# Graph attention on one core: two matrix products of an edge tile, cut into shorter ones

## The chip, the cores and the metric

The kernel runs on one core of a Trainium2 chip. Its engines work side by side and meet at semaphores: TensorE (PE for its products, PEld for the loads of their stationary operand), VectorE (DVE), ScalarE (ACT), GpSimd (POOL) and SyncE (SP, which issues most transfers). Each engine takes its instructions in the order in which they are written. The metric is the time of one execution in microseconds (us); lower is better.

## The reference, cut to what matters

For 400,000 edges, sorted by their target node, and 12,500 nodes, the reference computes an attention layer:

```
h = relu(layernorm(x));  msg_src = h @ w_src + b_src;  msg_dst = h @ w_dst
message = msg_src[src] + msg_dst[dst]                  # one row of 128 per edge
rad_w   = silu(silu(edge_attr_32 @ w1 + b1) @ w2 + b2) @ w3 + b3
message = (message * edge_weight * rad_w) @ w_sep + b_sep
alpha, value = 8 heads x (16, 16) of message
score = einsum(smooth_leaky_relu(alpha), alpha_dot)    # 8 scores per edge
att   = softmax of score over the edges of one target
out   = x + segment_sum(value * att, dst) @ w_proj + b_proj
```

The change touches two of these products: the last one of the radial network (`silu(...) @ w3`), and the scores.

## The kernel before, in words

After stages that look whether the edges come sorted (they do), transform the nodes and lay out tables, the main stage runs over 832 tiles of 512 edges (`NTILE`, `TE`). A tile consists of two items of 256 edges (`CE`). All that concerns an edge stands along the free axis, with channels on the 128 partitions. `stream` writes the program out in full, tile after tile, in groups of 16 (`G`); the order on every engine is the order in which `step(g, j)` calls its parts.

On TensorE one step for tile t does, in this order: the transposes of the gathered source rows into `xT_ps`; the radial network's first layer of tile t+1 (`z1`); the aggregation of tile t-28 (`aggregate`, into the upper columns of the two `rad_ps` banks); in every fourth step the scores of four finished tiles (`scores`); in some steps small products for the softmax; the product with `wa` into `a_ps`; the second layer of tile t+1 (`z2`); the product with `wv` into `v_ps`; the third radial layer of tile t+1 (`radial`, into the lower 256 columns of the two `rad_ps` banks); and the target's part of tile t+1 (`dst_part`, into `xT_ps`). Except for `dst_part` and the transposes these products are plain f32, for which the profile shows two instructions, each with its own weight load, per product that the code writes.

The radial product has a contraction of only 64 rows. Item 0 of the tile lies on partitions 0 to 63 of `h2`, item 1 on 64 to 127, and `w3` holds the same 64 rows twice. So the two items' products take the two row halves of the array (`tile_position=(FC * i, 0)`). The scores have only 32 output rows per tile, so the four tiles' products take the four column quarters of the array (`tile_position=(0, 32 * a)`) and write four partition quarters of the one bank `sc_ps`. A small product ahead of the main stage (L845, the scores' bias) also runs in column quarters, but there all four products of a quarter, eight instructions, are written before those of the next.

Around the radial product goes a loop through three engines: `a_ps` is read by ScalarE (`sil`), which then makes `h2` of the next tile; TensorE makes `rad_ps` from it; VectorE scales it into `rads` (L1096) and, with `xT_ps`, into `msgT` (L1140); and TensorE makes the next `a_ps` from `msgT`. In between, TensorE works on the other parts of the step.

Of the kernel before, what the change touches and what calls it, by code (L numbers as in the profile page):

```python
# [4 lines left out]
P = 128  # L5
N, E, C = 12500, 400000, 128
RAD, FC = 32, 64
H, AH = 8, 16
NB = -(-N // P)
CE = 2 * P  # L10
# [25 lines left out]
def need(eng, sem, count):  # L36

    if isinstance(count, int) and count <= 0:
        return
    eng.wait_ge(sem, count)  # L40
# [22 lines left out]
def gnn_kernel(nc, x, src, dst, edge_attr, edge_weight, w_src, b_src, w_dst, fc_w1, fc_b1, fc_w2, fc_b2,  # L63
# [6 lines left out]
    def sb(name, shape, dt=f32):  # L70
        return ctx.enter_context(nc.sbuf_tensor(name, shape, dt))
# [32 lines left out]
    with ctx:  # L104
# [11 lines left out]
        w3 = sb("w3", [P, C])  # L116
# [3 lines left out]
        adot = sb("adot", [P, 4, 32])  # L120
# [15 lines left out]
        sc_ps = ctx.enter_context(nc.psum_tensor("sc_ps", [P, 512], f32))  # L136
        misc_ps = ctx.enter_context(nc.psum_tensor("misc_ps", [P, 512], f32))
        rad_ps = ctx.enter_context(nc.psum_tensor("rad_ps", [P, 2, 512], f32))
# [10 lines left out]
        with ExitStack() as part, nc.Block() as block:  # L149
            def tb(name, shape, dt=f32):  # L150
                return part.enter_context(nc.sbuf_tensor(name, shape, dt))
# [699 lines left out]
        with ExitStack() as part, nc.Block() as block:  # L851
# [15 lines left out]
            h2 = tb("h2", [P, 2, CE])  # L867
            rads = tb("rads", [P, 2, TE])
            msgT = tb("msgT", [P, 2, TE])
            sil = tb("sil", [P, 8, TE])  # L870
# [350 lines left out]
            def _(pe):  # L1221
# [13 lines left out]
                def radial(g, j):  # L1235
                    t = G * g + j
                    pe.wait_ge(s_h2, t + 1)
                    need(pe, s_rads, t)
                    need(pe, s_run, 2 * (t - LAG))
                    for i in range(2):  # L1240
                        rows = slice(FC * i, FC * (i + 1))
                        last = pe.matmul(rad_ps[:, i, 0:CE], lhsT=w3[rows, :], rhs=h2[rows, j % 2], start=True, stop=True,  # L1242
                                         tile_position=(FC * i, 0))
                    last.then_inc(s_rad, 1)

                def dst_part(g, j):
# [25 lines left out]
                def scores(g, w):  # L1272

                    pe.wait_ge(s_al, G * g + 4 * w + 4)
                    if w == 0:
                        need(pe, s_soft, KS * (g - 1) + 1)
                    for a in range(4):
                        last = pe.matmul(sc_ps[32 * a:32 * a + 32, :], lhsT=adot[:, w], rhs=sil[:, (4 * w + a) % 8], start=(w == 0), stop=(w == 3),
                                         tile_position=(0, 32 * a), skip_group_check=True)
                    last.then_inc(s_sc, 1)  # L1280

                def soft(n, j):
# [19 lines left out]
                def step(g, j):  # L1302
# [14 lines left out]
                    if j % 4 == 0 and there(t - 1):  # L1317
                        scores(g if j else g - 1, j // 4 - 1 if j else 3)
                    if group(g - 1):
                        soft(g - 1, j)  # L1320
                    if there(t):
                        pe.wait_ge(s_msg, t + 1)
                        need(pe, s_al, t)
                        pe.matmul(a_ps[:, :], lhsT=wa[:, :], rhs=msgT[:, q], start=True, stop=True).then_inc(s_a, 1)  # L1324
                        if there(t + 1):
                            z2(*later(g, j, 1))
                        need(pe, s_vout, t)
                        for s in range(SUB):
                            last = pe.matmul(v_ps[:, s * P:(s + 1) * P], lhsT=msgT[:, q, s * P:(s + 1) * P], rhs=wv[:, :], start=True, stop=True)  # L1329
                        last.then_inc(s_v, 1)  # L1330
                        if there(t + 1):
                            radial(*later(g, j, 1))
                            dst_part(*later(g, j, 1))
                z1(0, 0)
                z2(0, 0)
                radial(0, 0)
                dst_part(0, 0)
                stream(pe, step)
# [173 lines left out]
```

## Time and profile before

| | |
|---|---|
| time, median of 3 runs | 6324.65 us (6295.19 to 6353.01) |
| the profiled execution's own time | 6325.95 us, its span 6324.2 us |
| main stage, all tiles under way | 465 to 6100 us of the span |
| TensorE's granted clock, mean of the span | 0.943 of full speed |

The span runs from the first to the last instruction of the program in the profiled execution. Durations below are of that one execution. Busy time of PE is the union of its products' records, whose ends are modelled; starts are better than ends for reckoning how long a piece of work holds the array.

### The profile page before, as it was taken

To read this page: it belongs to the slowest core of one execution; us is meant where nothing else is said; L and a number is where in the kernel's file an instruction comes from. 1 tells how busy PE (TensorE), PEld (TensorE's weight loads), DVE (VectorE), ACT (ScalarE), POOL (GpSimd) and SP (SyncE) were. 2 spreads that over 40 slices of the span, in tenths; PEclk is the share of its full clock that TensorE was granted. 3 is DMA by queue.
4 is the path that set the end of the run, shared out by engine and by line. 5 is a ranking of instruction groups with operands and counts; after the bars stand their busy time and mean duration, and the time that the engine had idled before them with its cause. 6 is when DMAs were issued, how large, how long until landed. Compare 5 with 4: busy or idle time off the path is not lost. (4 is left out here: it accounts for less than half of the span.)

```text
span 6324.2 us, 116650 instructions
## 1 busy us (share of the span) xinstructions
PE 5357.7 (85%) x33185; PEld 4062.7 (64%) x33185; DVE 4295.6 (68%) x8642; ACT 2109.9 (33%) x4768; POOL 3692.4 (58%) x3491
## 2 busy tenths in 40 slices
PE   4578888888888888888888888888888889888885
PEld 3456666666666666666666666666666666666664
DVE  5446766666676666767666667676776677777677
ACT  2333333333333333333333333333333333333321
POOL 2355666565666566666666656565665566666524
PEclk8799999999999999999999999999999999999985
DMA  5555665655665565656565556565655566666545
GB/s 176 163 151 161 167 169 162 162 162 156 164 163 162 161 162 162 172 160 170 161 165 162 160 164 167 162 171 156 170 164 156 158 168 171 168 169 165 159 104 131
DMA packets 1076155, 1020.87 MB, mean 161 GB/s; under 512 B 188372, under 2 KB 911096, under 8 KB 1075199
## 3 DMA queue, kind: packets, MB, share of 16 engines
q1 hardware_dynamic: 945211, 774.42, 43.7%
q0 software_dynamic: 108784, 223.44, 14.1%
q10 hardware_dynamic: 21524, 15.49, 0.9%
q8 instruction: 281, 4.60, 0.3%
q14 instruction: 355, 2.91, 0.2%
HBM read 863.59 MB, written 152.34 MB: 161 GB/s over the span
## 5 line engine op out<-in xcount | busy, mean ns | idle before, releaser
L1022 POOL DMA_INDIRECT gath<-msg_src,idx x3328 | 3562.2, 1070 | 2302.9 <-issue 1040.5
L1169 ACT ACTIVATE h<-z_ps,b 128x256 f32<-128x256 f32 x832 | 393.8, 473 | 2534.6 <-PE z_ps L1227 1659.6
L1268 PE MATMUL rad_ps<-wval,hot 128*128 128x136 f32 x6656 | 1013.3, 298 | 224.5 <-DVE rads L1096 184.2
L1324 PE MATMUL a_ps<-msgT,wa 128*128 128x512 f32 x1664 | 934.6, 644 | 176.5 <-DVE msgT L1140 164.1
L1268 PEld LDWEIGHTS rad_ps<-wval,hot 128*128 128x128 f32 x6656 | 890.7, 202 | 292.1 <-DVE rads L1096 225.3
L1096 DVE SCALAR_TENSOR_TENSOR rads<-rad_ps,b,ea_bc 128x512 f32<-128x512 f32 x832 | 623.2, 749 | 630.0 <-PE rad_ps L1242 321.0
L1140 DVE TENSOR_TENSOR msgT<-xT_ps,rads 128x512 f32<-128x512 f32 x832 | 575.7, 692 | 647.4 <-PE xT_ps L1308 372.6
L1208 ACT ACTIVATE sil<-a_ps,ba 128x512 f32<-128x512 f32 x832 | 571.7, 687 | 1293.2 <-PE a_ps L1324 700.0
L1329 PEld LDWEIGHTS v_ps<-wv,msgT 128*128 128x128 f32 x6656 | 874.3, 193 | 58.0 <-issue 13.3
L1329 PE MATMUL v_ps<-wv,msgT 128*128 128x128 f32 x6656 | 889.4, 277 | 0.0
L1242 PE MATMUL rad_ps<-h,w 64*128 64x256 f32 x3328 | 605.4, 442 | 329.3 <-ACT h L1175 202.9
L1152 DVE SCALAR_TENSOR_TENSOR sil<-a_ps,sil 128x512 f32<-128x512 f32 x832 | 566.4, 681 | 219.7 <-ACT sil L1208 113.4
L1255 PEld LDWEIGHTS xT_ps<-hotT,win 128*128 128x128 f32 x3328 | 462.6, 195 | 288.6 <-issue 288.6
L1255 PE MATMUL xT_ps<-hotT,win 128*128 128x256 f32 x3328 | 638.8, 316 | 0.0
L1233 PEld LDWEIGHTS z_ps<-h,w 128*128 128x128 f32 x1664 | 313.8, 193 | 482.7 <-issue 476.0
L1110 DVE TENSOR_TENSOR wval<-vals,wT 128x512 f32<-128x512 f32 x832 | 570.4, 686 | 0.0
L1104 DVE TENSOR_TENSOR hot<-iota_row,rel_tab 128x512 f32<-128x512 f32 x832 | 566.9, 681 | 0.0
L1227 PE MATMUL z_ps<-attr,w 128*128 128x128 f32 x3328 | 531.8, 284 | 19.9 <-DMA attr<-in_edge_attr_t 19.9
L1233 PE MATMUL z_ps<-h,w 128*128 128x256 f32 x1664 | 511.1, 389 | 40.1 <-issue 32.6
L1242 PEld LDWEIGHTS rad_ps<-h,w 64*128 64x128 f32 x3328 | 258.3, 190 | 442.7 <-ACT h L1175 214.5
L1324 PEld LDWEIGHTS a_ps<-msgT,wa 128*128 128x128 f32 x1664 | 258.6, 195 | 415.7 <-DVE msgT L1140 283.1
L1308 PE MATMUL xT_ps<-ident,gath 128*128 128x128 f32 x3328 | 523.7, 282 | 0.0
(227 smaller groups left out, 5129.4 us busy)
## 6 DMA issues: line engine op xcount, KB each, us to landing
win<-msg_dst SPq DMA_DIRECT2D x1664, 128.0 KB
ea_bc<-ea_rows SPq DMA_DIRECT2D x832, 256.0 KB
sums<-run SPq DMA_DIRECT2D x832, 136.0 KB
rel_bc<-rel_rows SPq DMA_DIRECT2D x832, 128.0 KB
attr<-in_edge_attr_t SPq DMA_DIRECT2D x1664, 32.0 KB
gath<-msg_src,idx POOLq DMA_INDIRECT x3328
msg_dst<-dst_parts SPq DMA_DIRECT2D x98, 128.0 KB, 1.9
pen_g<-pen_rows SPq DMA_DIRECT2D x208, 32.1 KB
```

The lines of the kernel that those rows point to most:

```text
L1022: pool.indirect_dma_start(gath[:, u, s], None, msg_src, bass.IndirectOffsetOnAxis(ap=idx[:, j // 8, at:at + 1], axis=0)).then_inc(s_gath[u ...
L1096: dve.scalar_tensor_tensor(rads[:, j % 2].rearrange("p (i e) -> p i e", i=2), rad_ps[:, :, 0:CE], b3[:, :], ea_bc[:, j % U].rearrange("p ( ...
L1104: dve.tensor_tensor(hot[:, u], iota_row[:, :].unsqueeze(1).broadcast_to((P, SUB, P)), rel_tab[:, bass.ds(SUB * a, SUB)].unsqueeze(2).broad ...
L1110: dve.tensor_tensor(wval[:, u, :, :, 0:AH], vals[:, bass.ds(G * (g % 2) + j, 1)].rearrange("p o s (h k) -> p (o s) h k", h=H), wT[:, :, at ...
L1140: dve.tensor_tensor(msgT[:, q], xT_ps[:, :], rads[:, q], ALU.mult).then_inc(s_msg, 1)
L1208: act.activation(sil[:, j % 8], a_ps[:, :], ACT.Silu, bias=ba[:, :]).then_inc(s_sil, 1)
L1233: pe.matmul(z_ps[:, 0:CE], lhsT=w2[:, :], rhs=h1[:, j % 2], start=True, stop=True).then_inc(s_z2, 1)
L1242: last = pe.matmul(rad_ps[:, i, 0:CE], lhsT=w3[rows, :], rhs=h2[rows, j % 2], start=True, stop=True, tile_position=(FC * i, 0))
L1255: last = pe.matmul(xT_ps[:, cols], lhsT=win[:, j % U, i, n], rhs=hotT[:, j % 2, cols], start=(i == 0 and n == 0), stop=False, skip_group_c ...
L1268: last = pe.matmul(rad_ps[:, i, CE:CE + AW], lhsT=hot[:, j % 2, s], rhs=wval[:, j % 2, s].rearrange("p h k -> p (h k)"), start=(r == 0), s ...
L1324: pe.matmul(a_ps[:, :], lhsT=wa[:, :], rhs=msgT[:, q], start=True, stop=True).then_inc(s_a, 1)
L1329: last = pe.matmul(v_ps[:, s * P:(s + 1) * P], lhsT=msgT[:, q, s * P:(s + 1) * P], rhs=wv[:, :], start=True, stop=True)
```

## The change

The radial product of each item is cut along its edges into two products of 128 columns. The loop over the cut is the outer one, so that the products alternate: item 0, item 1, item 0, item 1. The scores of each tile are cut into two products of 256 columns, first the four quarters with the first 256, then the four quarters with the last 256. The first half's first product clears the accumulation flags of its quarter; the second half relies on that. The columns streamed, the buffers, the semaphores and the order of all other work stay as they are.

```diff
-                    for i in range(2):
-                        rows = slice(FC * i, FC * (i + 1))
-                        last = pe.matmul(rad_ps[:, i, 0:CE], lhsT=w3[rows, :], rhs=h2[rows, j % 2], start=True, stop=True,
-                                         tile_position=(FC * i, 0))
+                    for r in range(2):
+                        for i in range(2):
+                            rows, edges_r = slice(FC * i, FC * (i + 1)), slice(r * P, (r + 1) * P)
+                            last = pe.matmul(rad_ps[:, i, edges_r], lhsT=w3[rows, :], rhs=h2[rows, j % 2, edges_r], start=True, stop=True,
+                                             tile_position=(FC * i, 0))
                     last.then_inc(s_rad, 1)
...
-                    for a in range(4):
-                        last = pe.matmul(sc_ps[32 * a:32 * a + 32, :], lhsT=adot[:, w], rhs=sil[:, (4 * w + a) % 8], start=(w == 0), stop=(w == 3),
-                                         tile_position=(0, 32 * a), skip_group_check=True)
+                    for half in range(2):
+                        cols = slice(CE * half, CE * (half + 1))
+                        for a in range(4):
+                            last = pe.matmul(sc_ps[32 * a:32 * a + 32, cols], lhsT=adot[:, w], rhs=sil[:, (4 * w + a) % 8, cols],
+                                             start=(w == 0 and half == 0), stop=(w == 3), tile_position=(0, 32 * a), skip_group_check=True)
                     last.then_inc(s_sc, 1)
```

On TensorE, one step with scores stands so in the program before (a row is a run of like products; `h` and `w` stand for the numbered activations and weights of the radial network):

```order
L1268 MATMUL rad_ps<-wval,hot 128x136 x4
L1278 MATMUL sc_ps<-sil,adot 32x512 x4
L1324 MATMUL a_ps<-msgT,wa 128x512
L1233 MATMUL z_ps<-h,w 128x256
L1329 MATMUL v_ps<-wv,msgT 128x128 x4
L1242 MATMUL rad_ps<-h,w 128x256 x2
L1255 MATMUL xT_ps<-hotT,win 128x256 x4
```

Nothing changes its place; what moved is only the cut of the two runs. The same step of the changed program, on the same engine (lines behind the cut are higher by one or three):

```order
L1269 MATMUL rad_ps<-wval,hot 128x136 x4
L1281 MATMUL sc_ps<-sil,adot 32x256 x8
L1327 MATMUL a_ps<-msgT,wa 128x512
L1233 MATMUL z_ps<-h,w 128x256
L1332 MATMUL v_ps<-wv,msgT 128x128 x4
L1243 MATMUL rad_ps<-h,w 128x128 x4
L1256 MATMUL xT_ps<-hotT,win 128x256 x4
```

The radial run has four products for two in every one of the 832 steps, the scores' run eight for four in 208 of them.

## Rows read from the trace of the kernel before

**Rows 1.** Page, part 1: busy us, share of the span, instructions

```profile
PE 5357.7 (85%) x33185; PEld 4062.7 (64%) x33185; DVE 4295.6 (68%) x8642; ACT 2109.9 (33%) x4768; POOL 3692.4 (58%) x3491
```

**Rows 2.** Main stage: length, busy us per engine, granted clock, DMA share, GB/s

```profile
465.00:6100.00 5635.00, 4945.22 (x31127) 3741.13 (x31125) 3898.23 (x7525) 1935.53 (x4269) 3439.67 (x3203) 0.97 0.60 164
```

**Rows 3.** Waits of PE: us in total, times, longest us

```profile
PE rad_ps L1242 <- ACT h L1175: 202.9, 59, 6.1
PE rad_ps L1268 <- DVE rads L1096: 184.2, 153, 4.0
PE a_ps L1324 <- DVE msgT L1140: 164.1, 242, 4.6
PE rad_ps L1242 <- issue: 118.8, 101, 5.0
PE z_ps L1233 <- issue: 32.6, 36, 5.0
```

**Rows 4.** Waits of DVE on PE

```profile
DVE msgT L1140 <- PE xT_ps L1308: 372.6, 413, 1.8
DVE rads L1096 <- PE rad_ps L1242: 321.0, 366, 3.2
```

**Rows 5.** Timeline, PE: start us, us from first start to last end

```profile
3001.97 1.06 PE L1278 MATMUL sc_ps<-sil,adot 128*32 128x512 f32 x8
3002.97 1.12 PE L1324 MATMUL a_ps<-msgT,wa 128*128 128x512 f32 x2
3003.93 0.59 PE L1233 MATMUL z_ps<-h,w 128*128 128x256 f32 x2
3004.36 1.05 PE L1329 MATMUL v_ps<-wv,msgT 128*128 128x128 f32 x8
3005.35 0.70 PE L1242 MATMUL rad_ps<-h,w 64*128 64x256 f32 x4
3005.98 0.74 PE L1255 MATMUL xT_ps<-hotT,win 128*128 128x256 f32 x4
3006.56 0.60 PE L1308 MATMUL xT_ps<-ident,gath 128*128 128x128 f32 x4
3007.00 0.61 PE L1227 MATMUL z_ps<-attr,w 128*128 128x128 f32 x4
```

**Rows 6.** Timeline, only what began by 3005.40 (radial) and 3002.02 (scores)

```profile
3005.35 0.19 PEld L1242 LDWEIGHTS rad_ps<-h,w 64*128 64x128 f32 x2
3005.35 0.49 PE L1242 MATMUL rad_ps<-h,w 64*128 64x256 f32 x2
...
3001.97 0.64 PE L1278 MATMUL sc_ps<-sil,adot 128*32 128x512 f32 x4
```

**Rows 7.** Tiles rad_ps, sc_ps, v_ps: count, ns min/median/max, first and last start

```profile
L1242 PE MATMUL rad_ps<-h,w x3328: 375/480/793, 256.9 to 6099.9; 64*128 64x256 f32 x196
L1278 PE MATMUL sc_ps<-sil,adot x1664: 592/617/1063, 306.6 to 6105.7; 128*32 128x512 f32 x185
L1329 PE MATMUL v_ps<-wv,msgT x6656: 272/275/426, 274.6 to 6103.9; 128*128 128x128 f32 x196
```

**Rows 8.** Page, part 3: queue of TensorE's instructions: packets, MB, share

```profile
q8 instruction: 281, 4.60, 0.3%
```

**Rows 9.** Timeline of the engines that read TensorE's results, same tile

```profile
3004.13 0.69 ACT L1208 ACTIVATE sil<-a_ps,ba 128x512 f32<-128x512 f32 x1 [2.63 <-PE a_ps L1324]
3006.64 0.75 DVE L1096 SCALAR_TENSOR_TENSOR rads<-rad_ps,b,ea_bc 128x512 f32<-128x512 f32 x1 [1.02 <-PE rad_ps L1242]
3008.14 0.69 DVE L1140 TENSOR_TENSOR msgT<-xT_ps,rads 128x512 f32<-128x512 f32 x1 [0.75 <-PE xT_ps L1308]
3008.20 0.47 ACT L1169 ACTIVATE h<-z_ps,b 128x256 f32<-128x256 f32 x1 [2.86 <-PE z_ps L1227]
```

**Rows 10.** Timeline, L845, quarters of eight in turn: by 232.47, and whole

```profile
232.34 0.29 PE L845 MATMUL rad_ps<-ba,adot 128*32 128x1 f32 x4
232.34 0.87 PE L845 MATMUL rad_ps<-ba,adot 128*32 128x1 f32 x32
```

## The prediction

> **What bounds the kernel now.** I read the page's totals first, then the main stage alone, then the waits, then one tile instruction by instruction. TensorE is the busiest engine by far, 85% of the span against 68% for VectorE [rows 1], and in the main stage it is busy 4945 of 5635 us, at a granted clock of 0.97 [rows 2]: what lengthens its work lengthens the kernel, nearly one for one. The other 690 us are waits. The largest are for `h2` ahead of the radial product, for `rads` ahead of the aggregation and for `msgT` ahead of `a_ps` [rows 3]; in turn VectorE waits for the radial product in 366 of the 832 tiles, and for `xT_ps` in 413 [rows 4]. So the radial product lies on the loop TensorE, VectorE, TensorE, and a later end of it isn't hidden: if TensorE is the bound it pushes the next product, and if the loop is, it pushes `rads`.
>
> **What the two runs cost now.** In a tile without a stall the radial run begins at 3005.35 and the next run at 3005.98 [rows 5]: a stage of 0.63 us. By 3005.40 two of its four instructions had begun, with 0.49 us from the first start to the last end, though each takes 480 ns (the longer, first kind; 375 the other) [rows 6, 7]. These two are one from each half: their two loads took 0.19 us together, where the loads of one array part, in the `v_ps` run below, follow 0.111 apart. So the halves already run side by side. The four lie in 0.70 us, the last takes 0.376, so starts spread over 0.324: about 0.104 of open weight load (480 less 376), one slot of about 0.213, and 0.007 between the halves. Per half that is a load and two slots, 0.426. The scores are alike: four of the eight instructions had begun within 0.02 us of each other (0.64 less 0.617) [rows 6, 7], and the stage from 3001.97 to 3002.97 [rows 5] is two slots of 0.427 and a short load. There is no overlap left to gain in either run.
>
> **The change, part by part.** *Radial.* Each half streams the same 256 columns, in four slots of 128 instead of two of 256. The price of a 128-column f32 slot with a load of its own stands in the `v_ps` run: eight in 1.05 us, the last taking 0.275, so seven steps in 0.775, 0.111 each [rows 5, 7]. Four are 0.444 against 0.426: +0.018 us per tile, 832 times: +15 us. The four new loads lie under the other slots, as the `v_ps` loads do; the first load is open in both. The lower bound is zero: a tile that stalls for something else swallows the 0.018.
>
> *Scores.* A slot of 256 columns with its load: `z2` starts at 3003.93 and `v_ps`, two slots later, at 3004.36, so 0.215; four are 0.86 against 0.854 [rows 5]. With the rounding of the starts this is +0.006 to +0.016; I take 0.016, 208 times: +3 us.
>
> *Instructions.* 832 x 4 radial products and 208 x 8 scores' instructions more are 4,992 products with as many loads: 15% on 66,370 [rows 1]. Their fetch grows from 4.60 MB in 281 packets by about 42 packets [rows 8]. Nothing in the rows prices that; the nearest is TensorE's wait laid to issue, 118.8 and 32.6 us [rows 3], of which 15% would be 23 us. I take zero, since the fetches have 0.3% of the DMA engines' time, and keep 23 for the range.
>
> *Waits.* None is added: the semaphores stand on the last product of each run as before, and no other queue is passed.
>
> The sum: 15 + 3 = +18 us on the profiled execution's 6325.95, 6344; that execution is 1.3 us above the median, so **6343 us**, 0.3% above before. Under about 1% (63 us) a measurement of this kernel, whose three runs spread over 58 us, can't tell a change from none. From the parts alone the range is 6325 to 6369, and with the runs' spread of 30 us to either side 6295 to 6399.
>
> **Rivals.** *Completions that come later: slower.* TensorE's results are seen late in its dense stretch. The radial run's last record ends at 3006.05 (3005.35 + 0.70), but `rads` starts at 3006.64; the transposes end at 3007.16, `msgT` starts at 3008.14; `z1` ends at 3007.61, and `h` starts at 3008.20; all three readers idled until then. Yet `sil` starts 0.04 us after the end of `a_ps` (3004.09) [rows 5, 9], where few long instructions are under way. If this lag is the price of many short instructions, 15% more of them stretch it. The waits of VectorE on it are 372.6 + 321.0 us [rows 4]; 15% is 104 us, with the 18 a time of 6447 us. It decides from a lag of 0.054 us more per tile (63 less 18, over 832). For it: the place, just behind the runs that become denser. Against it: nothing shows that the count of instructions causes the lag. This is the rival I fear most.
>
> *The second half held back: slower.* The products now stand item 0, item 1, item 0, item 1, and TensorE may look ahead only so far. In L845, with eight instructions of one quarter in a row, only four had begun after 0.13 us, 0.04 apart, and all 32 took 0.87 [rows 10]: quarters written so overlap only in part. If item 1's later products each tile begin a slot late, that is 0.111 x 832 = 92 us, and with the 18 a time of 6434. Against it: never more than two instructions (one f32 product) of a half stand in a row, and with two the scores' four quarters began together [rows 6].
>
> *The halves don't overlap today: faster.* If products began strictly in the order written, the radial run would now take three slots (0.64) and afterwards five short ones (0.555), the scores five of 0.427 (2.13) and then nine of 0.215 (1.94): 0.085 x 832 + 0.19 x 208 = 110 us less, 6325.95 - 110 - 1.3 = 6215. The rows contradict it: two radial instructions had begun at 3005.40, and the scores' stage lasted 1.00 us, not 2.13 [rows 5, 6].
>
> That order is a rule of the Trainium skill, "TensorE: Matmul & The Clock Gate", Part 3, which says of tiles in the array that products start and end in strict program order and that only weight loads for another row group go ahead. By that rule this change would be the gain just priced; the trace doesn't agree, as the two starts show.
>
> *The clock.* At 0.97, with levels of 1.2 and 2.4 GHz, about 6% of the main stage, 338 us, ran at the lower one [rows 2], which costs up to 169 us. If two thirds of that cost went, 113 us: 6325.95 + 18 - 113 - 1.3 = 6230. Nothing in the change fills TensorE's waits, so this is unlikely.
>
> **How the numbers follow.** The sum as worked out, within 1%: 0.57. Late completions: 0.25, with about a sixth of it too small to tell. Held-back half: 0.08. Clock: 0.07. Strict order today: 0.03. So faster 0.10, same 0.61, slower 0.29. The range reaches from the likeliest case's lower end, somewhat below it for part of the clock's case, to beyond both slower rivals: 6275 to 6475, leaving out about 2 in 10.
>
> **What would show it.** Right: eight radial instructions spread over 0.72 us, the next run starting 0.65 after them, two starts within 0.01 us in every slot; the scores' stage 1.00 to 1.03 us; `rads` no later behind the radial run than now; about 323 instruction packets. A held-back half shows as a radial stage over 0.72 us with lone starts; late completions as larger waits of VectorE on `rad_ps` and `xT_ps` while the radial stage itself is as forecast; a gain as a radial stage under 0.60. Wrong would be, above all, a cost per instruction that no duration shows.

## The result, and the profile after

| kernel | median | ratio to before |
|---|---|---|
| before | 6322.2 us (13 runs, 6286 to 6353) | 1 |
| changed | 6378.5 us (13 runs, 6348 to 6411) | 1.0101 [1.0073, 1.0129] |

The change costs 56 us as the medians stand and 64 by the ratio, where +18 was forecast. The time lies in the range, but two terms of the sum missed by more than the sum did, in opposite directions. The profiled execution of the changed kernel took 6403.0 us, its span 6401.3.

The first look goes to what had been forecast of the runs themselves. The totals of the page and the queue of TensorE's instructions ([rows 1, 8]):

```profile
PE 5363.8 (84%) x38177; PEld 4313.5 (67%) x38177; DVE 4272.7 (67%) x8642; ACT 2110.0 (33%) x4768; POOL 3696.0 (58%) x3491
...
q8 instruction: 320, 5.24, 0.3%
```

There are 4,992 more products, as worked out, and 39 more packets of instructions (42 forecast). TensorE's busy time rose by 6 us only, so the lost time is waiting. The timeline of a step with scores, with the engines that read its results ([rows 5, 9]; start us, us from first start to last end, in brackets the idle time before, and what ended it):

```profile
1686.18 1.07 PE L1281 MATMUL sc_ps<-sil,adot 128*32 128x256 f32 x16
...
1687.18 1.12 PE L1327 MATMUL a_ps<-msgT,wa 128*128 128x512 f32 x2
...
1688.08 0.94 POOL L1022 DMA_INDIRECT gath<-msg_src,idx  x1 [0.30 <-issue]
1688.14 0.59 PE L1233 MATMUL z_ps<-h,w 128*128 128x256 f32 x2
...
1688.57 1.05 PE L1332 MATMUL v_ps<-wv,msgT 128*128 128x128 f32 x8
...
1689.33 1.88 POOL L1022 DMA_INDIRECT gath<-msg_src,idx  x1 [0.30 <-issue]
...
1690.23 0.69 ACT L1208 ACTIVATE sil<-a_ps,ba 128x512 f32<-128x512 f32 x1 [2.16 <-remote]
1690.82 0.47 ACT L1175 ACTIVATE h<-z_ps,b 128x256 f32<-128x256 f32 x1
...
1691.34 0.71 PE L1243 MATMUL rad_ps<-h,w 64*128 64x128 f32 x8 [1.71 <-issue]
1691.98 0.73 PE L1256 MATMUL xT_ps<-hotT,win 128*128 128x256 f32 x4
```

The stages are as forecast: the scores 1.00 us, the radial product 0.64 us. The radial run's eight instructions also start as worked out. The windows of its first moments, of that line alone (length, busy us and instructions of PE and PEld, granted clock, DMA share, GB/s; [rows 6]):

```profile
1691.34:1691.39 0.05, 0.05 (x2) 0.05 (x2) 1.00 0.48 147
1691.34:1691.60 0.26, 0.26 (x4) 0.26 (x6) 1.00 0.45 131
1691.34:1691.70 0.36, 0.36 (x6) 0.36 (x8) 1.00 0.37 105
```

Two starts in every slot, the last slots 0.11 us apart. But the same step shows a stall that no stage contains. The last record of `a_ps` ends at 1688.30 (1687.18 + 1.12). ScalarE had been idle since 1688.07, and yet `sil` starts at 1690.23. With `sil` the second layer `h` is late (1690.82), and TensorE stands still for 1.71 us ahead of the radial product. "Remote" is the profile's word for a wait whose end it finds no instruction for: the signal came 1.9 us after the work, as far as the modelled end of `a_ps` tells; the two runs behind it, `z2` and `v_ps`, started without delay.

Waits of TensorE and VectorE ([rows 3, 4]; us in total, times, longest us):

```profile
PE rad_ps L1269 <- DVE rads L1096: 325.6, 299, 4.0
PE a_ps L1327 <- DVE msgT L1140: 212.1, 254, 4.1
PE rad_ps L1243 <- ACT h L1175: 122.7, 37, 6.8
PE rad_ps L1243 <- issue: 72.2, 59, 4.7
...
DVE rads L1096 <- PE rad_ps L1243: 511.5, 481, 3.2
DVE rads L1096 <- remote: 442.6, 182, 4.5
DVE msgT L1140 <- remote: 432.2, 313, 6.4
...
DVE msgT L1140 <- PE xT_ps L1311: 94.4, 141, 1.4
...
ACT sil L1208 <- remote: 219.1, 48, 6.9
```

Against before, the waits ahead of the aggregation rose by 141 us and those ahead of the radial product (`h` and issue) fell by 127, from 321.7 to 194.9; those for `msgT` ahead of `a_ps` rose by 48. In sum they are 62 us more. Two effects seem to be mixed, so the parts were run apart.

### The profile page after: what moved, and what is told of

The parts are those of the page before. It is cut to its first block and busy times, and to the rows that moved or that the text cites. A ratio compares the mean times of both kernels' runs of the same rounds, so it can differ in the third digit from the quotient of the medians.

```text
span 6401.3 us, 126634 instructions
## 1 busy us (share of the span) xinstructions
PE 5363.8 (84%) x38177; PEld 4313.5 (67%) x38177; DVE 4272.7 (67%) x8642; ACT 2110.0 (33%) x4768; POOL 3696.0 (58%) x3491
## 3 DMA queue, kind: packets, MB, share of 16 engines
q1 hardware_dynamic: 945211, 774.42, 43.3%
## 5 line engine op out<-in xcount | busy, mean ns | idle before, releaser
L1269 PE MATMUL rad_ps<-wval,hot 128*128 128x136 f32 x6656 | 1036.4, 301 | 397.5 <-DVE rads L1096 325.6
L1243 PE MATMUL rad_ps<-h,w 64*128 64x128 f32 x6656 | 606.5, 302 | 195.5 <-ACT h L1175 122.7
L1243 PEld LDWEIGHTS rad_ps<-h,w 64*128 64x128 f32 x6656 | 444.6, 190 | 303.8 <-ACT h L1175 129.8
```

The costliest lines, as they stand in the source:

```text
L1243: last = pe.matmul(rad_ps[:, i, edges_r], lhsT=w3[rows, :], rhs=h2[rows, j % 2, edges_r], start=True, stop=True, tile_position=(FC * i, 0))
L1269: last = pe.matmul(rad_ps[:, i, CE:CE + AW], lhsT=hot[:, j % 2, s], rhs=wval[:, j % 2, s].rearrange("p h k -> p (h k)"), start=(r == 0), s ...
```

## The experiments

In each table, "`sil` late" is the mean time from the last record of `a_ps` to the start of `sil`, over the 207 recorded steps with scores, and "`rads` late" the mean from the last record of the radial run to the start of `rads`; both are worked out from all records of a trace, and both also hold the steps in which the reader is still at other work. The waits are TensorE's, ahead of the radial product (`h` and issue) and ahead of the aggregation (`rads`).

### The two cuts apart

e1 has the radial part of the change and leaves the scores as before:

```diff
+for r in range(2):
+    for i in range(2):
+        last = pe.matmul(rad_ps[:, i, edges_r], lhsT=w3[rows, :], rhs=h2[rows, j % 2, edges_r], ...)
```

e2 has the scores' part and leaves the radial product as before:

```diff
+for half in range(2):
+    for a in range(4):
+        last = pe.matmul(sc_ps[32 * a:32 * a + 32, cols], lhsT=adot[:, w], rhs=sil[:, (4 * w + a) % 8, cols], ...)
```

> The radial cut alone, the scores as before. The changed kernel stands 64 us (1.0%) above before; the forecast's slots account for 18. Theory A (the completion of the radial run is seen later because the run is denser): nearly all of the 64 comes from here: +50 to +62 us, ratio 1.008 to 1.010; VectorE's waits on rad_ps rise from 321 us to about 500, and the waits on rads ahead of the aggregation from 184 to about 320, as in the changed kernel. Theory B (the slots alone, as forecast; the rest lies in the scores): +15 us, ratio 1.002, waits on rad_ps about 330. Theory C (every added instruction costs the same wherever it stands): 1664 of the 2496 added products are here, so two thirds: +43 us, ratio 1.007. The stage is the same in all three: 0.65 us.

> The scores' cut alone, the radial product as before. Theory A: the slots alone, +3 us, ratio 1.000 to 1.001; waits as in the kernel before. Theory B: what the radial slots don't explain, +49 us, ratio 1.008. Theory C: one third of the added products, +21 us, ratio 1.003. The scores' stage lasts 1.00 to 1.03 us in all three.

| kernel | time | ratio | `sil` late | `rads` late | waits ahead of radial | ahead of aggregation |
|---|---|---|---|---|---|---|
| before | 6321.4 | 1 | 0.68 | 0.66 | 321.7 | 184.2 |
| e1, radial | 6291.8 | 0.9945 [0.9923, 0.9967] | 0.16 | 1.12 | 100.0 | 351.7 |
| e2, scores | 6477.7 | 1.0240 [1.0209, 1.0272] | 1.28 | 0.56 | 432.3 | 162.4 |
| changed, from its own group | 6378.5 | 1.0101 [1.0073, 1.0129] | 0.60 | 1.09 | 194.9 | 325.6 |

All three theories fell in their numbers. The radial cut, on which theory A had laid the loss, is a gain of 35 us by the ratio (0.55%). The scores' cut, an edit forecast at +3 us, costs 152 us alone and 1.57% (1.0101 over 0.9945, 99 us) behind the radial cut. The stage doesn't explain it; e2's waits do:

```profile
PE rad_ps L1242 <- ACT h L1175: 288.0, 80, 6.2
...
PE rad_ps L1242 <- issue: 144.3, 119, 5.1
...
ACT sil L1208 <- remote: 417.5, 115, 6.7
```

and those of e1:

```profile
PE rad_ps L1269 <- DVE rads L1096: 351.7, 308, 4.1
PE a_ps L1325 <- DVE msgT L1140: 230.7, 272, 4.9
PE rad_ps L1243 <- issue: 50.7, 57, 4.5
PE rad_ps L1243 <- ACT h L1175: 49.3, 15, 5.5
...
ACT sil L1208 <- remote: 69.0, 18, 6.4
```

`sil`'s waits of this kind are 306.9 us (92 times) in the kernel before. They rise with the scores' cut and fall with the radial one, and TensorE's waits ahead of the radial product follow them. In sum over the 207 steps `sil` is later by 125 us in e2 than before ((1.28 - 0.68) x 207), and by 91 us in the changed kernel than in e1: near what the times say, 152 and 99. It is the signal that is late: ScalarE is still at other work at the end of `a_ps` in 11 of the 207 steps in before, 15 in e2 and none in e1 and the changed kernel. Where the trace records the signal of `a_ps` in these steps (147 to 159 of them), it stands in the mean 0.91 us behind the last record of `a_ps` in before, 1.60 in e2, 0.19 in e1 and 0.74 in the changed kernel, and `sil` starts 0.02 us behind the signal. So late completions are the cause, as theory A has it, but the signal that matters is that of `a_ps`, right behind the scores, and not that of the radial run. That one became later too with the radial cut (0.66 to 1.12 us), without making the kernel slower. Why a denser run ahead of `a_ps` makes its signal later, no run shows.

### More of each cut

e4 makes the radial cut four times as fine as before, f3 does so with the scores:

```diff
-for r in range(2):        # e1: 128 columns
+for r in range(4):        # e4: 64 columns
...
-for half in range(2):     # e2: 256 columns
+for quarter in range(4):  # f3: 128 columns
```

> The radial product in eight products of 64 columns, alternating as before between the halves, so 16 instructions per tile for 8 of the changed kernel and 4 of before; the scores as before. Slots: between 0.056 us (columns) and 0.111 us (a load each), so a stage of 0.65 to 1.09 us and +15 to +384 us by slots alone; the trace's stage tells which. Theory A: the completions get later still, three times the excess of the radial cut over its slots (3 x 45 = 135 us) on top of the slots that the stage shows, with waits of VectorE on rad_ps well above 500. Theory B: only what the stage shows. Theory C: 4992 added products at 64/2496 us each, 128 us, on top of longer slots.

> A larger dose of the scores' cut alone: sixteen products of 128 columns (32 instructions for 16 in the cut and 8 in before), radial product as before. Slots of 0.111 for eight per quarter, so the stage stays near 1.0 us. Theory P, with lateness that grows with the instructions of the run: two cuts cost three times what one cost, 152 us: +300 to +450 us, ratio 1.05 to 1.07. Theory S (the cost comes from the moment at which completions and other traffic fall, not from the count): anything between 0 and +150 us, ratio 1.00 to 1.024. Slots alone: +5 us.

e4 took 6422.7 us, ratio 1.0152 [1.0117, 1.0186]. Its radial stage lasts 1.04 us for 0.63, from the timeline:

```profile
3003.24 1.11 PE L1243 MATMUL rad_ps<-h,w 64*128 64x64 f32 x16
3004.28 0.74 PE L1256 MATMUL xT_ps<-hotT,win 128*128 128x256 f32 x4
```

So a slot costs 0.11 us at 64 columns as at 128. That is 0.41 x 832 = 341 us more work on the busiest engine, and the kernel became 96 us slower: less than a third. Its waits:

```profile
PE rad_ps L1269 <- DVE rads L1096: 437.5, 491, 2.4
PE rad_ps L1243 <- ACT h L1175: 62.7, 24, 3.5
PE rad_ps L1243 <- issue: 62.5, 69, 2.6
...
PE a_ps L1325 <- DVE msgT L1140: 43.3, 28, 12.9
```

Ahead of the radial product they are 125.2 us (321.7 before) and on `msgT` 43.3 (164.1), against 437.5 ahead of the aggregation (184.2): 64 us less, and with the smaller ones of the main stage 106. More came back by the clock: from 465 to 6100 us TensorE spent 389 us at 1.2 GHz in before and 126 in e4, and half of the difference, 131 us, is the most that this can save. 341 less 106 and 131 is 104. `rads` starts 1.19 us behind the run, hardly later than in e1, so theory A's extra 135 us isn't there; B's 341 us fell as well, and C.

f3 took 6734.4 us, ratio 1.0479 [1.0446, 1.0512]; the chip of this group runs the kernel before in 6433.5 us, so only ratios are compared across groups. It is twice the price of one cut (0.0479 against 0.0240): theory S ended at 1.024, and theory P's lower end was 1.05, so both missed. One part of it is `sil`, late by 1.60 us, 190 us more than before over the 207 steps; another is new, and stands in the run itself. Two rows of its timeline, and a row of its waits:

```profile
3015.68 1.69 PE L1280 MATMUL sc_ps<-sil,adot 128*32 128x128 f32 x32
3017.30 1.12 PE L1326 MATMUL a_ps<-msgT,wa 128*128 128x512 f32 x2
...
PE sc_ps L1280 <- issue: 80.3, 175, 1.3
```

The stage was to be 1.0 us and is so in the fastest steps (1.01), but its mean over the recorded steps is 1.9, for 1.1 in before, some 160 us in 208 steps: TensorE itself is held up inside a long run of short instructions (the waits of `sc_ps` laid to issue are not in before's list). By what, no run shows; the two parts together are more than the 308 us measured, so not all of both is lost time.

### As many products elsewhere

```diff
-pe.matmul(a_ps[:, :], lhsT=wa, rhs=msgT[:, q], ...)
+for r in range(2): ...                        # 256 columns each
-pe.matmul(z_ps[:, 0:CE], lhsT=w2, rhs=h1[:, j % 2], ...)
+for r in range(2): ...                        # 128 columns each
```

> As many added products as the radial cut has, but elsewhere: the alpha product a_ps in two of 256 columns and the second radial layer z2 in two of 128, both on the whole array; radial product and scores as before. Slots by the rows of before: a_ps four of 0.215 for 0.96 less an open load of 0.1, 0.00; z2 four of 0.111 for two of 0.215, +0.014 a tile, +12 us. Theory A: these slots alone, 0 to +15 us, ratio 1.000 to 1.002, VectorE's waits on rad_ps near 321 us. Theory B: the same. Theory C: +43 us, ratio 1.007.

6403.5 us, ratio 1.0117 [1.0085, 1.0149], +74 us: above theory C's 43 and far above the 0 to 15 of the other two. `sil` isn't later (0.67 us), but the signal of `z2`, where the trace records it, stands in the mean 0.76 us behind its last record for 0.52 in before, and the waits ahead of the radial product are 402.2 us, 80 more than before. This run alone can't tell a cost per instruction from a cost of late signals on the way to `h`; the same number of products made e1 faster, though, so a price per product that is the same everywhere is excluded.

### The scores behind `z2`

```diff
-if j % 4 == 0 and there(t - 1): scores(...)      # ahead of a_ps
 pe.matmul(a_ps ...); z2(...)
+if j % 4 == 0 and there(t - 1): scores(...)
```

> The changed kernel with its scores' run moved behind z2 of the same step, so that a_ps no longer stands behind sixteen short instructions; nothing else. The single cuts gave 0.9945 (radial) and 1.024 (scores), the two together 1.0101, while the scores' stage itself measures 1.00 us cut and uncut; in the changed kernel the sum over ScalarE's waits for a_ps that the profile can't place (remote) is 219 us in 48 times against 69 in 18 with the radial cut alone. Theory P (the completion of a_ps is seen late behind a dense scores' run, so sil, h2 and the radial product come late): the cost of the scores' cut goes, 6378 less about 90: 6290, ratio to before 0.995. Rival R (the cost comes with the number of instructions in the tile, not with their place ahead of a_ps): no gain, 1.010. Rival K (the scores' run covered the wait for msgT, 212 us in 254 tiles or 0.34 us per tile without scores; moved, 208 tiles more wait so): +71 on either: 6361 with P, 6449 with R.

> The radial cut alone, with the uncut scores' run moved behind z2. The radial cut alone measures 6292. Theory P: little late behind the uncut run (ScalarE's unplaced waits for a_ps 69 us), so at most 40 us are to be had: 6250 to 6290. Rival K: +71 for the lost cover, 6320 to 6360. If P holds in f1 and K doesn't, f1 and f2 come out alike within 10 us, since the cut no longer matters at its new place.

> The changed kernel once more, on the chip of the next run, since the kernel before took 6434 us on the chip on which the moved scores ran and 6321 on the others. Ratio to before 1.010 if the chip is like the first ones; the time itself is for comparison with the next run.

> The changed kernel with the scores' run behind z2, once more, beside the changed kernel itself. Theory P (the scores' cut costs because a_ps stands right behind it): 50 to 100 us below the changed kernel. Rival K (the lost cover for msgT): level with it or above.

| kernel | time | ratio to before of its group |
|---|---|---|
| f1, both cuts, scores behind `z2` | 6356.2 | 0.9885 [0.9859, 0.9910] |
| f2, radial cut, scores behind `z2` | 6343.1 | 0.9870 [0.9844, 0.9897] |
| changed, again | 6396.1 | 1.0114 [1.0087, 1.0140] |
| f1's kernel, again | 6284.5 | 0.9934 [0.9908, 0.9960] |

Behind `z2` the cut costs nothing: 112 us less than the changed kernel on the same chip (50 to 100 expected), and no more than the uncut run at that place (f1 and f2, 0.15% apart). Theory P holds, R fell, and K's lost cover doesn't show: the waits for `msgT` fell from 214 to 117 us, and those for `rads` rose from 330 to 512 without harm. The waits of the second run of f1's kernel, with `sil`'s unplaced waits down to 34.1 us (189.1 in the changed kernel beside it):

```profile
PE rad_ps L1269 <- DVE rads L1096: 512.1, 506, 3.4
PE a_ps L1327 <- DVE msgT L1140: 117.1, 119, 9.5
PE rad_ps L1243 <- issue: 48.8, 61, 4.4
...
PE rad_ps L1243 <- ACT h L1175: 29.1, 10, 5.4
```

This version beats both kernels, and so does e1. Between the two nothing is settled: e1 has 0.9945 on its chip, this version 0.9885 on one chip and 0.9934 on another.

### Where the lateness comes from

```diff
-for s in range(SUB):      # GpSimd: four row gathers per tile
+for s in range(1):
...
```

The kernels of this section leave out three quarters of the source rows: all four transposes of a tile take the first gather's, and the counts waited for follow.

> The scores' cut alone (6478 us) with one row gather per tile in place of four; the other three quarters of a tile take the first gather's rows, so that part of the computation is left out. GpSimd's gather instructions fall from 3328 to 832, about 0.94 us each saved, 2350 us less on GpSimd, which is not the bound. Theory G (TensorE's completions are seen late while gathers are being written out): lateness goes, VectorE's unplaced waits and those on xT_ps and rad_ps fall to under a third, and the kernel nears the sum of TensorE's stages: 5800 to 6150 us. Theory P: lateness and time stay, 6420 to 6480, as TensorE's instructions are the same.

> The kernel before with one row gather per tile for four; three quarters of a tile take the first gather's rows, so that part of the computation is left out. With the scores cut the same edit gave 5246 us and completions seen at once. Theory G (the lateness, and with it the price of the scores' cut, comes with the gathers): 5243 us (5246 less the 3 us of slots that were forecast for the scores), within 10. Rival C (the price of the cut is a cost of its instructions that the gathers don't touch): 152 us less than 5246: about 5095.

> The changed kernel with one row gather per tile for four, with the same part of the computation left out. Theory G: the whole change costs what its slots cost: +15 us for the radial product and +3 for the scores on the kernel before with one gather, so about 5261 us, a ratio of 1.0034 between the two. Rival C: 64 us or more apart, or the radial cut's gain of about 30 us shows here too.

| with one gather per tile | time | ratio to before | `sil` late | `rads` late |
|---|---|---|---|---|
| g1, before | 5242.9 | 0.8289 [0.8265, 0.8313] | 0.04 | 0.14 |
| f4, scores' cut | 5246.1 | 0.8159 [0.8135, 0.8182] | 0.04 | 0.15 |
| g3, changed | 5252.6 | 0.8302 [0.8281, 0.8324] | 0.04 | 0.14 |

Without three of the four gathers no completion is late any more, TensorE waits for next to nothing in the main stage (8 us on `msgT`), and over 1000 us go. g1's window of its main stage:

```profile
465.00:5000.00 4535.00, 4535.00 (x30619) 3534.92 (x30618) 3821.26 (x7411) 1898.75 (x4200) 1007.05 (x789) 1.00 0.60 166
```

TensorE is busy in all of 4535 us at full granted clock. The DMA engines' share, 0.60, and the 166 GB/s are those of before [rows 2]: it isn't the traffic as a whole that delays the signals, but the gathers. Theory G holds to 1 us for g1 (5243 expected) and to 8 for g3 (5261); for f4 it had the direction, but 5246 us lies 550 below its range. And here the sum of the slots can be read by itself, from the gap of 9.8 us between g3 and g1. At the median the radial stage is 0.645 us for 0.633, 10 us in 832 tiles, and the scores' 1.001 for 0.996, 1 us in 208. Two rows of g3's timeline show its radial stage at 0.65 us:

```profile
2003.01 0.71 PE L1243 MATMUL rad_ps<-h,w 64*128 64x128 f32 x8
2003.66 0.74 PE L1256 MATMUL xT_ps<-hotT,win 128*128 128x256 f32 x4
```

and two of g1's the uncut one at 0.63:

```profile
2004.11 0.70 PE L1242 MATMUL rad_ps<-h,w 64*128 64x256 f32 x4
2004.74 0.75 PE L1255 MATMUL xT_ps<-hotT,win 128*128 128x256 f32 x4
```

What of a gather delays TensorE's signals isn't settled: GpSimd's work on the instruction, about 0.94 us each, or the row packets that follow; no run took one without the other. The Trainium skill, "DMA: Bandwidth & Descriptors", section "SWDGE vs HWDGE vs iDMA", says that for transfers issued by GpSimd a program on GpSimd computes the descriptors and appends them to rings in SBUF, which transfers issued from SyncE don't use. That would set the gathers apart from the other traffic; no run here shows that it is the reason.

## Why the prediction was right or wrong

**Right, by the traces.** The halves already ran side by side, a slot of 128 columns costs 0.11 us, the stages became 0.64 to 0.65 and 1.00 us, the fetch costs nothing that can be seen. Where completions come at once, the whole change costs 9.8 us against the 18 of the sum (0.012 and 0.005 us a run for the 0.018 and 0.016 taken). The rival of the strict order is refuted by the changed kernel as well: e1's gain is not overlap won, since its stage grew. Of the rule of the Trainium skill named there ("TensorE: Matmul & The Clock Gate", Part 3), two starts within 0.05 us contradict what the prediction made of it, both instructions of item 0 ahead of item 1's; the trace doesn't tell in which order the four are issued, so the rule itself is not refuted. The second half isn't held back either.

**Wrong: the scores' term.** It was put at 0.016 x 208 = +3 us. It measures +99 us behind the radial cut and +152 alone, with the stage as forecast. The step that failed is "Waits. None is added". No wait is added in the code, but the wait of `sil` on `a_ps` got longer, because `a_ps` stands right behind the run that became denser. All that spoke for a prompt signal there was one row, `sil` 0.04 us behind `a_ps` [rows 9]. That was one tile: over all steps with scores before, 28% had `sil` more than 0.4 us late, and ScalarE's own waits hold 306.9 us there.

**Wrong: the radial term.** Put at +15 us, it measures -35 with the gathers at work. `rads` did come later, as "late completions" said and as the forecast denied ("no later behind the radial run than now"): 0.66 to 1.12 us. TensorE then waits longer ahead of the aggregation (+167 us in e1) and for `msgT` (+67), and less ahead of the radial product (-222): in sum 12 us more, so the gain is not waiting saved. But the long waits became fewer: from 465 to 6100 us, before has 90 of over 2 us and e1 59, and `sil` is earlier in the steps without scores as well (0.19 us behind `a_ps` for 0.47). That a pause ahead of the aggregation lets the signals catch up before `a_ps` is my reading of it; in e1, e4 and f1 the two go together, no run shows it alone. What the trace leaves for the gain is the clock. After a long wait the clock can fall, as in the changed kernel, where TensorE had stood idle for 1.84 us before 1436.14:

```profile
1434.00:1437.00 3.00, 1.16 (x12) 0.85 (x12) 0.78 (x2) 1.20 (x3) 1.35 (x2) 1.00 0.73 230
1437.00:1440.60 3.60, 3.60 (x19) 3.60 (x19) 2.55 (x4) 0.96 (x2) 1.28 (x1) 0.53 0.35 87
```

From 465 to 6100 us the records of the clock hold 389 us at 1.2 GHz in before, 209 in e1, 297 in the changed kernel and 481 in e2; half of each is the most that it cost, so up to 90 us of e1's gain and 46 of e2's loss. For e1, 10 us of slots and 12 of waits less up to 90 of clock make -68, where -35 was measured; for e2, 94 of waits and up to 46 of clock make 140, where 152 was measured. The prediction's case of the clock, dismissed since "nothing in the change fills TensorE's waits", had this much in it. Waits, slots and clock together account for the measured times only to within some 40 us.

**Wrong: the bound.** "What lengthens its work lengthens the kernel, nearly one for one" fails in e4, 341 us of work for 96 of time, and the other way round in e2, 152 us of time without work. With 690 us of waits the main stage is bound by the loop of signals, and only g1, at 4535 of 4535 us, by TensorE.

**The rival.** "Completions that come later" named the mechanism. It was priced from the count of instructions and from VectorE's waits on `rad_ps` and `xT_ps`, where the lateness grew most and cost nothing in sum. With +99 and -35 the two terms came out at +64: that the time lies near the forecast is luck, two misses of opposite sign.

## What to carry to other kernels

A run of TensorE is not priced by its own stage alone: ask which signal stands right behind it and which engine sits waiting for that signal. The lag between the last record of a product and its reader is a quantity to take over all tiles, in each position, before a row of it is believed. Where it is large, moving a dense run away from a signal on the loop was worth more (112 us) than any cut of it, and the gathers of another engine can be the reason.

## What the runs showed of the hardware

With one gather per tile the readers of TensorE's results start 0.04 us (`a_ps`) and 0.05 us (radial run) after the last record where they stand idle. With four gathers per tile they start 0.16 to 1.60 us after it in the mean where the scores run just ahead of `a_ps`, and 0.53 to 1.48 us behind the radial run; the share and the rate of the DMA traffic are the same in both. Leaving three of the four out takes 1080 us of 6323, TensorE's waits and nearly all its time at 1.2 GHz in the main stage among them. Products of 64 columns, each with a load of its own, follow each other 0.11 us apart like those of 128.
